# Attention with a tree FFN: two head pairs per slot, half-array products side by side

## The diff under test

A slot now holds two pairs (a "quad"). TensorE starts it with the attended values of the two pairs of three slots ago and the scores of both of its own pairs. Then come one projection, a piece of the values, the transposes of both pairs of two slots ago, the second projection, the output projection and the extras of the row. The transposes are written to the banks of the scores of the same parity, which now are four; ps_p is gone. There are 8 probability buffers for 4, and 4 buffers of the row extremes, sums and reciprocals for 2. The orders on VectorE, ScalarE and GpSimd follow the new slots, and s_done and exp_done are one semaphore each, with one count per pair.

```diff
-    PBUF = 4
-    SLOTS = BATCH * PAIRS
-    LOOP = 2 * PAIRS
-    FIRST, START = -2, PAIRS
-    TURNS = (SLOTS - START) // LOOP
+    WP = 512 // P
+    QUADS = PAIRS // 2
+    SLOTS = BATCH * QUADS
+    LOOP = 2 * QUADS
+    FIRST, START = -1, 2 * QUADS
+    TURNS = (SLOTS - START) // LOOP - 1
     END = START + TURNS * LOOP
-    E_LAG, I_LAG, T_LAG, K_LAG, V_LAG, O_LAG = 1, 2, 3, 4, 5, 7
-    SUM_SLOT = O_LAG - 1
-    LAST = SLOTS + SUM_SLOT + 1
-    TWOS = PAIRS // 2
+    PLOOP = 2 * LOOP
+    T_LAG, V_LAG, O_LAG = 2, 3, 4
+    LAST = SLOTS + O_LAG
+    PBUF, TBUF, LBUF = 8, 4, 4
...
-        ps_s = [bank("ps_s0"), bank("ps_s1")]
-        ps_p = [bank("ps_p0"), bank("ps_p1")]
+        ps_s = [[bank(f"ps_s{j}{h}") for h in range(2)] for j in range(2)]
         ps_t = bank("ps_t")
         ps_o = bank("ps_o")
         ps_w = bank("ps_w")
         ps_x = bank("ps_x")
...
+            def scores(p, turn):
+                i = p % 2
+                wait(pe, qk_kept, p + 1, turn, PLOOP)
+                if p == 1:
+                    pe.wait_ge(wqk_split, 4)
                 for h in range(2):
-                    wait(pe, pt_kept[h], g, turn, LOOP)
-                    for n in range(BLOCKS // P):
-                        last = nc.tensor.transpose(ps_p[h][:, n * P:(n + 1) * P],
-                                                   p_sb[g % PBUF][:, h, n * P:(n + 1) * P], ident[:])
-                    last.then_inc(pt_done[h], 1)
-            def scores(g, turn):
-                wait(pe, qk_kept, g + 1, turn, LOOP)
-                i = g % 2
+                    wait(pe, pt_kept[h], p - 2 * (T_LAG + 1) + 1, turn, PLOOP)
                 for t, (lo, hi) in enumerate(((0, P), (P, BLOCKS))):
                     for h in range(2):
-                        if t == 0:
-                            wait(pe, low_made[h], g, turn, LOOP)
                         d = slice(h * DH, (h + 1) * DH)
-                        last = nc.tensor.matmul(ps_s[h][:, lo:hi], qk[i][d, 0, t * P:(t + 1) * P],
+                        last = nc.tensor.matmul(ps_s[i][h][:, lo:hi], qk[i][d, 0, t * P:(t + 1) * P],
                                                 qk[i][d, 1, 0:hi - lo], start=True, stop=True)
-                        if t == 1:
-                            last.then_inc(s_done[h], 1)
-            def project(g, turn):
-                b, n = g // PAIRS, g % PAIRS
+                last.then_inc(s_done, 1)
...
+            def transpose_probabilities(p, turn):
+                wait(pe, p_scaled, p + 1, turn, PLOOP)
+                for h in range(2):
+                    wait(pe, low_made[h], min(p + 2 * T_LAG + 1, 2 * SLOTS), turn, PLOOP)
+                    for n in range(BLOCKS // P):
+                        last = nc.tensor.transpose(ps_s[p % 2][h][:, n * P:(n + 1) * P],
+                                                   p_sb[p % PBUF][:, h, n * P:(n + 1) * P], ident[:])
+                    last.then_inc(pt_done[h], 1)
...
+            def project(p, turn):
+                b, n = p // PAIRS, p % PAIRS
                 if n == 0:
                     wait(pe, xt_split, b + 1, turn, 2)
                 if b == 0 and n % WP == 0:
                     pe.wait_ge(wqk_split, 2 * (n // WP + 1))
-                wait(pe, qk_kept, g, turn, LOOP)
+                wait(pe, qk_kept, p, turn, PLOOP)
...
+            def attend(q, turn):
+                b, n = q // QUADS, 2 * (q % QUADS)
                 if n == 0:
                     wait(pe, v_kept, VQ * (b + 1), turn, 2 * VQ)
+                if q == 0:
+                    pe.wait_ge(lw_kept, 1)
                 for h in range(2):
-                    wait(pe, pt_kept[h], g + 2, turn, LOOP)
-                wait(pe, at_split, g // 2, turn, LOOP // 2)
+                    wait(pe, pt_kept[h], 2 * q + 2, turn, PLOOP)
+                wait(pe, at_split, q, turn, LOOP)
...
-            def slot(g, turn):
-                b, n = g // PAIRS, g % PAIRS
-                if is_pair(g):
-                    scores(g, turn)
-                if is_pair(g + 2):
-                    project(g + 2, turn)
-                if n == SUM_SLOT and is_row(b - 1):
-                    transpose_out(b - 1, turn)
-                if is_pair(g - T_LAG):
-                    transpose_probabilities(g - T_LAG, turn)
-                if g == FIRST:
-                    transpose_weights(1)
-                    make_rw()
-                if n == 0 and is_row(b):
+            def slot(q, turn):
+                b, n = q // QUADS, q % QUADS
+                if is_quad(q - V_LAG):
+                    attend(q - V_LAG, turn)
+                if n == 0 and is_row(b - 2):
+                    transpose_out(b - 2, turn)
+                if is_quad(q):
+                    scores(2 * q, turn)
+                    scores(2 * q + 1, turn)
+                if is_quad(q + 1):
+                    project(2 * q + 2, turn)
+                if q == 0:
+                    make_lw()
+                    values(0, 0, None)
+                if n < 3 and is_row(b):
+                    values(b, n + 1, turn)
+                if n == 3 and 0 < b + 1 < BATCH:
+                    values(b + 1, 0, turn)
+                if is_quad(q - T_LAG):
+                    transpose_probabilities(2 * (q - T_LAG), turn)
+                    transpose_probabilities(2 * (q - T_LAG) + 1, turn)
+                if is_quad(q + 1):
+                    project(2 * q + 3, turn)
+                if n == 3 and is_row(b - 1):
+                    leaves_out(b - 1, turn)
+                if is_quad(q - O_LAG):
+                    project_out(q - O_LAG, turn)
+                if n == 0 and is_row(b - 1):
+                    transpose_leaves(b - 1, turn)
+                if n == 1 and is_row(b):
                     gate_logits(b, turn)
-                if n == 1 and is_row(b - 1):
-                    transpose_leaves(b - 1, turn)
                 if n == 2 and is_row(b + 1):
                     transpose_x(b + 1, turn)
-                if n >= VQ and 0 < b + 1 < BATCH:
-                    values(b + 1, n - VQ, turn)
-                if g == 1:
-                    make_lw()
-                if 0 <= g < VQ:
-                    values(0, g, None)
-                if (g - V_LAG) % 2 == 0 and is_pair(g - V_LAG):
-                    attend(g - V_LAG, turn)
-                if n == 3 and is_row(b - 1):
-                    leaves_out(b - 1, turn)
-                if (g - O_LAG) % 2 == 0 and is_pair(g - O_LAG):
-                    project_out(g - O_LAG, turn)
...
+            def mask_scores(p, turn):
+                wait(dve, pt_done[1], p - PBUF + 1, turn, PLOOP)
+                wait(dve, exp_done, p - LBUF + 1, turn, PLOOP)
+                wait(dve, s_done, p + 1, turn, PLOOP)
+                dve.sem_inc(waits_over, 1)
...
+            def slot(q, turn):
+                b, n = q // QUADS, q % QUADS
+                if n == 1 and is_row(b - 1):
                     split_leaves(b - 1, turn)
-                if is_pair(g):
-                    mask_scores(g, turn)
-                if n == 0 and is_row(b + 1):
+                if n == 3 and 0 < b + 1 < BATCH:
+                    split_xt(b + 1, turn)
+                if is_quad(q):
+                    mask_scores(2 * q, turn)
+                if is_quad(q - 1):
+                    invert_totals(2 * q - 1, turn)
+                if is_quad(q):
+                    mask_scores(2 * q + 1, turn)
+                if n == 0 and is_row(b - 2):
+                    finish(b - 2, turn)
+                if is_quad(q - V_LAG):
+                    split_attended(q - V_LAG, turn)
+                if is_quad(q - T_LAG):
+                    keep_transposed(2 * (q - T_LAG), turn)
+                    keep_transposed(2 * (q - T_LAG) + 1, turn)
+                if is_quad(q):
+                    invert_totals(2 * q, turn)
+                if q == 0:
+                    keep_values(0, 0, None)
+                if n < 3 and is_row(b):
+                    keep_values(b, n + 1, turn)
+                if n == 3 and 0 < b + 1 < BATCH:
+                    keep_values(b + 1, 0, turn)
+                if n == 0 and is_row(b + 1) and is_row(b):
                     row_stats(b + 1, turn)
                 if n == 1 and is_row(b + 1):
                     normalize(b + 1, turn)
-                if n == 3 and is_row(b + 1):
-                    split_xt(b + 1, turn)
-                if n >= VQ and 0 < b + 1 < BATCH:
-                    keep_values(b + 1, n - VQ, turn)
-                if n == SUM_SLOT and is_row(b - 1):
-                    finish(b - 1, turn)
-                if g == FIRST:
-                    split_projection_weights(2)
-                    split_projection_weights(3)
-                if g == 2:
-                    dve.wait_ge(lw_kept, 1)
-                    V.tensor_copy(lw_hi[:], lw[:]).then_inc(lw_rounded, 1)
-                    split_weights(lw_hi[:], lw_lo[:], lw[:], lw_rounded, lw_split)
```

(196 more changed lines are left out.)

94 lines of the change are left out of this document (36 added, 58 removed).

## The program it belongs to

```python
xn = (x - mean(x)) / sqrt(var(x) + 1e-5)
Q, K, V = xn @ W_Q + b_Q, xn @ W_K + b_K, xn @ W_V + b_V          # per head
P = softmax(where(causal, -inf, Q @ K.T) / 8)
attn = concat_heads(P @ V) @ W_O + b_O
gate = sigmoid((xn @ Wq.T) @ routers.T)                            # 255 per token
leaf = product of the branch probabilities along each of 256 paths
ffn = (leaf @ leaf_values) @ Wout_w.T + Wout_b
out = x + attn + ffn
```

## The kernel as it stood

| | |
|---|---|
| median of 3 runs | 1111.56 us (1111.33 to 1111.95) |
| profiled execution, its own time | 1112.91 us |
| its span | 1111.1 us |
| TensorE matmul busy | 1096.5 us (99%) |
| VectorE busy | 749.4 us (67%) |
| ScalarE busy | 871.5 us (78%) |
| GpSimd busy | 623.4 us (56%) |
| granted TensorE clock | full in all 40 slices |
| ScalarE copies of a projection, L705 and L706 | 471 and 467 ns, one behind the other |
| ScalarE rounding of attended values, L714 | 599 ns |
| VectorE copy of transposes, L523 | 547 ns |
| GpSimd scaling, L795 | 830 ns, two per pair |

### Its profile

One profiled execution on the slowest core, in us unless ns is written; L12 is line 12 of the kernel. 1 busy time (PEld: TensorE's weight loads), 2 busy tenths in 40 slices (PEclk: granted clock), 3 DMA queues, 4 the chain that ended last, 5 costly groups with the idle time before them and its releaser, 6 DMA issues.

```text
span 1111.1 us, 31016 instructions
## 1 busy us (share of the span) xinstructions
PE 1096.5 (99%) x8982; PEld 858.7 (77%) x8982; DVE 749.4 (67%) x3149; ACT 871.5 (78%) x3049; POOL 623.4 (56%) x907
## 2 busy tenths in 40 slices
PE   7999999999999999999999999999999999999998
PEld 5777777777777777777777777777777777777776
DVE  6766667667766676766667766676766667667654
ACT  6778788778877787887788777878777888778785
POOL 3645665556665456654565645566555655546662
PEclk9999999999999999999999999999999999999999
DMA  4000000000000000000000000000000000000000
GB/s 124 11 11 6 6 10 11 10 10 1 10 11 10 10 3 8 10 10 10 5 5 10 10 11 10 0 10 10 11 10 5 6 10 11 10 10 0 5 6 10
DMA packets 22473, 12.35 MB, mean 11 GB/s; under 512 B 3568, under 2 KB 21744, under 8 KB 22384
## 3 DMA queue, kind: packets, MB, share of 16 engines
q1 hardware_dynamic: 22384, 11.55, 3.7%
HBM read 7.35 MB, written 4.19 MB: 10 GB/s over the span
## 4 chain that ended last, share of the span: by engine, by line
PE 97%; DMA 1%; ACT 0%; DVE 0%; issue 0%; SPq 0%; DVEq 0%; ACTq 0%
PE ps_s L341 20%; PE ps_o L373 17%; PE ps_p L329 15%; PE ps_t L295 10%; PE ps_w L393 10%; PE ps_t L297 5%; PE ps_t L296 5%; PE ps_x L297 3%; PE ps_x L295 3%; PE ps_x L296 3%; PE ps_w L432 3%; PE ps_x L422 1%; DMA bv_b<-in_bv 1%; PE ps_w L401 1%; PE ps_x L443 1%
## 5 line engine op out<-in xcount | busy, mean ns | idle before, releaser
L795 POOL TENSOR_TENSOR p_sb<-p_sb,inv 128x256 f32<-128x256 f32 (+1 forms) x512 | 413.7, 830 | 391.8 <-DVE inv L530 391.8
L695 ACT ACTIVATE p_sb<-p_sb,low 128x128 f32<-128x128 f32 (+1 forms) x1024 | 452.0, 452 | 0.0
L542 DVE CUSTOM_DVE_ANT_0 p_sb<-ps_s,mask 128x128 f32<-128x128 f32 (+1 forms) x1024 | 303.8, 352 | 106.9 <-PE ps_s L341 106.6
L341 PE MATMUL ps_s<-qk 64*128 64x128 f32 (+1 forms) x2048 | 240.5, 350 | 0.1
L714 ACT ACTIVATE at_hi<-ps_o 128x512 fp32r<-128x512 f32 x128 | 76.6, 599 | 175.6 <-PE ps_o L373 175.6
L329 PE MATMUL ps_p<-ident,p_sb 128*128 128x128 f32 x1536 | 210.7, 273 | 2.9 <-DVE pt_sb L523 2.2
L695 ACT ACTIVATION_READ_ACCUMULATOR p_sb<-p_sb,low 128x1 f32 x1024 | 202.5, 198 | 0.0
L373 PE MATMUL ps_o<-pt_sb,v_sb 128*64 128x256 f32 (+1 forms) x2048 | 194.7, 332 | 0.9 <-DVE pt_sb L523 0.9
L373 PEld LDWEIGHTS ps_o<-pt_sb,v_sb 128*64 128x64 f32 x2048 | 126.8, 136 | 71.5 <-issue 33.4
L329 PEld LDWEIGHTS ps_p<-ident,p_sb 128*128 128x128 f32 x1536 | 172.6, 140 | 6.9 <-issue 3.0
L341 PEld LDWEIGHTS ps_s<-qk 64*128 64x128 f32 x2048 | 137.2, 186 | 50.3 <-ACT qk L706 22.2
(11 more groups left out here) (98 smaller groups left out, 1441.5 us busy)
## 6 DMA issues: line engine op xcount, KB each, us to landing
xin<-in_x SPq DMA_DIRECT2D x32, 128.0 KB, 2.1
out<-res SPq DMA_DIRECT2D x32, 128.0 KB, 1.8
wqt<-in_wq_t SPq DMA_DIRECT2D x2, 256.0 KB, 2.9
wkt<-in_wk_t SPq DMA_DIRECT2D x2, 256.0 KB, 3.1
wv_f<-in_wv SPq DMA_DIRECT2D x1, 512.0 KB, 5.4
bv_b<-in_bv SPq DMA_DIRECT2D x1, 512.0 KB, 8.3
wo_f<-in_wo SPq DMA_DIRECT2D x1, 512.0 KB, 5.5
lvt<-in_leaf_values_t SPq DMA_DIRECT2D x1, 128.0 KB, 4.6
```

The source lines that it names most:

```text
L341: last = nc.tensor.matmul(ps_s[h][:, lo:hi], qk[i][d, 0, t * P:(t + 1) * P], qk[i][d, 1, 0:hi - lo], start=True, stop=True)
L542: last = V.tensor_tensor_reduce(p[:, h, lo:hi], ps_s[h][:, lo:hi], mask[:, lo:hi], 1.0, MASKED, ALU.add, ALU.min, low[i][:, h, t:t + 1])
L695: last = A.activation(p[:, h, lo:hi], p[:, h, lo:hi], ACT.Exp, bias=low[i][:, h, t:t + 1], scale=-1.0, accum_out=total[i][:, h, t:t + 1])
L795: last = G.tensor_tensor(p[:, :, lo:hi], p[:, :, lo:hi], r[:, :, t:t + 1].to_broadcast([P, 2, hi - lo]), ALU.mult)
```

## Measured

The edit cost 2.0% of the run time.

The changed kernel takes 1134.53 us (median of 4 runs, 1133.26 to 1134.65) where the kernel before took 1111.69 us beside it: a ratio of 1.0203, 95% interval 1.0185 to 1.0221. That is 2% slower; 1118 was predicted, with 1070 to 1142 as the range. The span of the profiled execution is 1132.8 us.

The account below looks back on a forecast made before the run. A loop through the one bank ps_t was taken to bound the kernel: 8.67 us less 0.1 to 0.3, so 8.4 to 8.7 us times 128 slots plus some 28 us, 1103 to 1141; predicted 1118 us, range 1070 to 1142.

Parts of the forecast that it names:

- the loop: Scores, VectorE's mask, ScalarE's exponentials, rounding and copy out of ps_t, then TensorE back to scores: 8.67 us per slot against 8.5 before.
- the merge of blocks: On TensorE, two of three half-array blocks per two pairs merged away, one exit from the transposes: about 0.7 us saved per slot.
- The price assumed for entering and leaving a half-array block: On TensorE, changing between half-array and full-array products: estimated 0.3 us for entering and leaving a block.
- the allowance taken off that sum: Cheaper TensorE step from attended values to scores, no full-array product between: may take 0.1 to 0.3 us off 8.67.
- The chance of 0.43 for faster: Whole kernel faster than before: chance 0.43, beside 0.07 for same and 0.50 for slower.
- The 1055 us given for that case: Step to scores nearly free and ScalarE's copy ending before the transposes: slot towards 8.0 us, time about 1055 us.
- The estimate of some 1030 us for TensorE alone: TensorE's own work after the change: 7.8 us per slot, about 1030 us in all, not expected to be reached.

## Looking back

### Why the prediction had the cause right and the size wrong

**The cause.** The change made the kernel slower because it closed a loop across engines that is longer than TensorE's work. In each slot the second projection needs the one bank ps_t, which ScalarE empties only behind two heads' exponentials and the rounding of attended values, all of which come behind this slot's masked scores in ScalarE's order; everything else of the slot and the next scores follow on TensorE. In the trace the loop runs 8.64 us per slot of two pairs on average, where two pairs took 8.49 us before (8.637 and 8.495 unrounded): 0.142 x 128 = 18 us of the measured 22.8 us. The other 4 us lie at the head and the tail of the run, outside the steady slots. The loop as cause is shown by two ways to shorten it that remove no work. With the output projection and the leaves' product put ahead of the second projection the kernel took 1061.5 us instead of 1134.5; with ScalarE's copy moved ahead of the second head's exponentials it took 1065.2 us.

**What the merge of blocks brings was right in kind and put a little high.** The prediction put it at about 0.7 us of TensorE per slot. The wait cost 0.70 us per slot on average (1.93 us from the first transpose to the second projection, against 1.23 us where nothing waits); 8.64 less 0.70 is 7.94 us of work, 0.55 us less than before. The price assumed for entering and leaving a half-array block, 0.3 us, measured 0.41 us with a projection put back between the two scores (3.42 against 3.01 us). By difference, only some 0.14 us are left for the other part of the merge, attended values next to scores, and the transposes in one block. The Trainium skill, "TensorEngine Tiling (Array Packing)", section "Key Properties", says that a change of the tiling mode drains TensorE. The trace agrees in so far as a change to the full array and back costs time, the 0.41 us.

**The loop was right as well, link by link.** It was summed to 8.67 us from the trace of before and ran in 8.64 us. In one slot its links measured 1.13 us from scores to mask (1.13 assumed), 0.76 to the exponentials with a signal (0.64 and a signal), 0.89, 0.48 and 0.87 on ScalarE (0.88, 0.50, 0.88), 0.87 for the copy with its signal (0.84 and a signal), 0.82 for the projection (0.81) and 1.45 for the attended values (1.45). The output projection took 0.71 us (0.79); with the row's extras it was 1.42 us on average (1.44). No link is off by more than some 0.1 us.

**The step that failed is the allowance taken off that sum.** The prediction took 0.1 to 0.3 us off the loop, because attended values now go over to scores without a full-array product between them. It called 1118 us the middle of 1103 to 1141, which would be 1122; 1118 us is 8.52 us per slot, 0.15 below the sum. So it forecast a loss of 6 us, and 23 us were measured, though the time lies in the stated range. The step got no cheaper inside the loop: attended values start 1.45 us ahead of what follows, as they did before, the scores still start 1.13 us ahead of the mask, and the 16 scores take 1.51 us behind attended values and behind a full-array product alike. What the merge saves lies for the most part between the scores and the transposes, in the second pair's scores, and there TensorE gains only a longer wait. The unshaded sum, 8.67 x 128 + 28 = 1138 us, would have been 3 us from the measured 1134.5. The chance of 0.43 for faster had the same weakness: it needed the copy to end before the transposes, and the sum already had the copy 0.7 us too late. The 1055 us given for that case was close to what the kernel took once the loop was shortened, 1061.5 and 1065.2 us.

**What the prediction did not see is the second loop.** The rounding also leads, through VectorE's split, its copies of the transposes and of the values, to the extra work in the bank ps_x and the attended values. In the changed kernel this loop had 0.4 to 0.8 us to spare (from the end of the copied values to the start of the extra work), so it did not set the measured time. It decides what a repair gives: with the copy ahead of the rounding, the wait on ps_t was gone from all but two slots and the kernel still took 1113.3 us; with the rounding behind both the exponentials and the copy it took 1203.0 us. These two were forecast at 1028 and 1073 us from the first loop alone.

**Rivals.** That the transposes suffer from sharing banks with the scores is excluded by the trace: they waited 0.6 us in the whole run, and the scores never waited for the copies of the transposes. That one semaphore for both heads' scores delays the mask is excluded too: it starts 1.13 us behind the scores before and after. That ScalarE lacks time is excluded by a run: with the same instructions in another order the kernel took 1065.2 us. The estimate of some 1030 us for TensorE alone was not reached. The repaired kernels run in 8.05 and 8.06 us per slot, where 7.8 us had been assumed: 7.94 us is TensorE's work, and some 0.11 us, 14 us in all, is the second loop, which, mostly in one slot of four, makes TensorE wait for the copied values. Which part of TensorE's work was put too low was not tested.

### What to carry to other kernels

When work is reordered to save time on the bound engine, follow every single-buffered bank once around through all engines and sum the loop from start-to-start distances; the period is the longest loop or the bound engine's work, whichever is more. If such a sum comes out longer than the bound engine's work, take nothing off for a step whose saving lies outside the loop. Before a repair, sum the other loops that share its instructions, and read their slack in every kind of slot: here a copy of 0.72 us on ScalarE, put ahead of the rounding, shortened one loop and made the next one set the time.

### What the runs showed of the hardware

- Entering and leaving the full array between two blocks of half-array scores costs 0.41 us (3.42 against 3.01 us for the same products), more than the 0.3 us estimated from single steps. From attended values (64 columns per product) to scores (64 rows), a change of shape too, no more was seen than to a full-array block: 1.45 us from start to start either way. Nor was it seen to be cheaper than the step from the full array: the 16 scores behind either take 1.51 us.
- The idle time that the timeline gives for TensorE, 0.50 us, was less than the 0.74 us that the starts show. The Trainium skill, "Perfetto Trace Analysis", section "Tensor Engine Instruction (MATMUL, LD_WEIGHTS)", says that the profiler computes the end of such an instruction and doesn't observe it. The starts of this trace agree: the 12 transposes are given 1.47 us, and the next product starts 1.23 us after them where nothing waits. These 0.24 us are what the idle time lacks.
